# A hint for the jump back in the batch loop of attention, on four engines

**Trace summary.** One profiled execution on the slowest core, in us unless ns is written; L12 is line 12 of the kernel. 1 busy time (PEld: TensorE's weight loads), 2 busy tenths in 40 slices (PEclk: granted clock), 3 DMA queues, 4 the chain that ended last, 5 costly groups with the idle time before them and its releaser, 6 DMA issues. The chain is left out here.

```text
span 1463.0 us, 33960 instructions
## 1 busy us (share of the span) xinstructions
PE 1258.1 (86%) x8515; PEld 875.5 (60%) x8516; DVE 1093.3 (75%) x3360; ACT 857.3 (59%) x1851; POOL 495.0 (34%) x610
## 2 busy tenths in 40 slices
PE   4599699696996997969979958799999999999995
PEld 2377577575775875757757744444555555555553
DVE  4488688686885886868858854678888777777774
ACT  2788688686886886867868843443222333333332
POOL 2223233233232332332323301077841443344343
PEclk9699899898998998999989989999999999999998
DMA  5567587677685876775857784433672333333332
GB/s 163 166 203 253 176 261 227 199 237 225 193 262 161 254 234 195 235 247 169 271 176 237 233 261 168 143 112 125 212 185 62 57 54 54 57 56 55 54 57 29
DMA packets 211404, 245.65 MB, mean 168 GB/s; under 512 B 25177, under 2 KB 171361, under 8 KB 211265
## 3 DMA queue, kind: packets, MB, share of 16 engines
q1 hardware_dynamic: 193280, 210.18, 46.9%
q0 software_dynamic: 17984, 33.67, 10.6%
HBM read 128.62 MB, written 115.18 MB: 167 GB/s over the span
## 5 line engine op out<-in xcount | busy, mean ns | idle before, releaser
L1456 PE MATMUL ph<-W,xT 128*128 (+1 forms) x824 | 389.6, 596 | 0.0
L493 DVE COPY PT<-pT 128x384 f32<-128x384 f32 (+3 forms) x512 | 249.8, 488 | 99.9 <-PE pT L651 95.4
L371 ACT ACTIVATE S<-S,low 128x128 f32<-128x128 f32 (+3 forms) x515 | 288.5, 561 | 46.6 <-DVE low L486 34.8
L651 PE MATMUL pT<-ident,S 128*128 128x128 f32 x1280 | 242.6, 288 | 83.7 <-issue 68.0
L366 ACT ACTIVATE E<-pE 128x128 f32<-128x128 f32 (+3 forms) x532 | 227.8, 430 | 103.5 <-PE pE L639 100.4
L486 DVE CUSTOM_DVE_ANT_0 S<-pK,R 128x128 f32<-128x128 f32 (+3 forms) x516 | 247.3, 479 | 7.3 <-PE pK L644 5.6
L311 POOL TENSOR_SCALAR_AFFINE_SELECT R<-R 128x512 f32<-128x512 f32 x130 | 82.6, 635 | 457.0 <-DMA R<-rel 456.3
L651 PEld LDWEIGHTS pT<-ident,S 128*128 128x128 f32 x1280 | 149.5, 145 | 117.6 <-issue 65.8
L639 PE MATMUL pE<-er,qz 128*128 128x128 f32 (+3 forms) x532 | 181.4, 345 | 38.0 <-ACT E L366 30.9
L644 PE MATMUL pK<-kz,qz 128*128 128x128 f32 (+3 forms) x516 | 207.4, 403 | 0.3 <-DVE low L486 0.3
L1456 PEld LDWEIGHTS ph<-W,xT 128*128 128x128 f32 x824 | 141.5, 192 | 100.3 <-issue 100.3
(11 more groups left out here) (165 smaller groups left out, 1976.5 us busy)
## 6 DMA issues: line engine op xcount, KB each, us to landing
rel<-E SPq DMA_DIRECT2D x33, 1024.0 KB, 5.2
R<-rel SPq DMA_DIRECT2D x33, 1024.0 KB, 7.0
rel<-E SPq DMA_DIRECT2D x33, 768.0 KB, 4.1
R<-rel SPq DMA_DIRECT2D x33, 768.0 KB, 7.0
rel<-E SPq DMA_DIRECT2D x33, 512.0 KB, 4.5
R<-rel SPq DMA_DIRECT2D x33, 512.0 KB, 5.2
scratch<-in_L_ffn_w_dram SPq DMA_DIRECT2D x40, 256.0 KB, 3.7
xrow<-slot_rows SPq DMA_DIRECT2D x71, 128.0 KB, 2.0
```

The source lines that it names most:

```text
L371: nc.scalar.activation(s, s, ACT.Exp, bias=low[i][:, h:h + 1], scale=-1.0).then_inc(expd, 1)
L493: nc.vector.tensor_copy(PT[n % 2][:, h, 0:i + 1, :], place(n, h)[:, 0:i + 1, :]).then_inc(t_out, 1)
L651: last = nc.tensor.transpose(place(n, h)[:, j, :], S[i][:, h, j * P:(j + 1) * P], ident[:])
L1456: return nc.tensor.matmul(ph[k][:], xT[k][:, c, :], W13[:, e, c, at:at + F2], start=(c == 0), stop=(c == KD - 1))
```

**Old kernel.**

| | us |
|---|---|
| median of 3 runs | 1466.69 (1466.45 to 1470.71) |
| profiled execution: time / span | 1464.7 / 1463.0 |
| TensorE matmul busy | 1258.1 (86%), mean granted clock 0.951 |
| VectorE busy | 1093.3 (75%) |
| ScalarE busy | 857.3 (59%) |
| GpSimd busy | 495.0 (34%) |

**Task.**

```python
def attention_ref(query, key, value, Wq, bq, Wk, bk, Wv, bv, Er):
    q, k, v = ...                                  # projections, split in 16 heads of 16
    QEr = jnp.einsum('bhsd,ld->bhsl', q, Er)
    Srel = _skew(QEr)
    QK = jnp.einsum('bhsd,bhtd->bhst', q, k)
    attn = (QK + Srel) / math.sqrt(16)
    attn = softmax(where(causal, attn, -inf))
    return einsum('bhst,bhtd->bhsd', attn, v)      # heads put together again

x = x + tanh(g_xattn[0]) * attention_ref(_layernorm(x), ctx, ctx, ...)
x = x + tanh(g_ffn[0]) * ffn_ref(_layernorm(x), ...)
```

**Change tried.** Each of the four compute engines opened its batch loop with its own `Fori`. Now the loop is opened for that one engine with `hint_back_edge=True`: a branch hint instruction stands at the head of the body and names the compare-and-branch at the end of it and its target, the head. Bodies, trip counts and semaphores are as before, and SyncE's loop has no hint.

```diff
@@ gpsimd @@
-            with pool.Fori(0, BATCH) as b:
+            with nc.Fori(0, BATCH, engines=[mybir.EngineType.Pool], hint_back_edge=True) as b:
@@ scalar @@
-            with act.Fori(0, BATCH) as b:
+            with nc.Fori(0, BATCH, engines=[mybir.EngineType.Activation], hint_back_edge=True) as b:
@@ vector @@
-            with dve.Fori(0, BATCH) as b:
+            with nc.Fori(0, BATCH, engines=[mybir.EngineType.DVE], hint_back_edge=True) as b:
@@ tensor @@
-            with pe.Fori(0, BATCH) as b:
+            with nc.Fori(0, BATCH, engines=[mybir.EngineType.PE], hint_back_edge=True) as b:
```

**Effect.** New time over old: 0.9483, so faster.

| | before | after |
|---|---|---|
| median, us | 1466.89 (4 runs, 1466.45 to 1470.71) | 1392.57 (4 runs, 1392.37 to 1393.28) |
| ratio | | 0.9483, 95% interval 0.9470 to 0.9495 |
| span of the profiled execution, us | 1463.0 | 1391.0 |
| mean granted clock | 0.951 | 0.974 |

A forecast was written before the change was run, and what follows sets the result against it. The prediction took TensorE to set the pace within the batch loop. Its terms, 68 + 14 - 10 - 7 = 65 us, taken from 1466.7 us gave about 1402 us, range 1386 to 1437 us.

The forecast's parts named there:

- TensorE waits for the instructions at the loop head: At the batch loop's jumps back: seven TensorE waits no semaphore explains, 68.0 us in total, read as waiting for code.
- The other engines are not the cause: At the pause between passes: ScalarE starts the next pass at 159.65 us, then waits for TensorE; no separate size given.
- If the head is fetched ahead: At the batch loop's jumps back: the early hint gets the loop head fetched ahead, so most of 68.0 us goes.
- 14 us forecast as 2 us per boundary: Behind each pause: the granted clock of 0.53 slows TensorE; estimated gain 2 us per boundary, 14 us in all.
- 7 us taken off again for DMA traffic and a late fetch: At each boundary: DMA engines lose catch-up time and the fetch may be partly late; loss 1 us each, 7 us.
- Leaving the loop may cost one gap, about 10 us: At the loop's exit: the last pass's hint points the wrong way, possibly costing one similar gap, about 10 us.

**Why the forecast of about 1402 us held, and where its steps were off.**

**The main cause.** Between the passes of the batch loop TensorE stood still for 9.7 us on average, seven times, 68.0 us in all, and no semaphore released it. The wait was for its own code at the loop head: with the hint on the other three engines alone the kernel took 1467.9 us against 1467.8 before and kept 68.1 us of such gaps; with the hint on TensorE alone they were gone and the kernel took 1416.8 us. A second, shorter wait of the same kind lay hidden under it, on VectorE: 19.5 us in seven waits once TensorE no longer paused. With the hint on both the kernel took 1391.9 us, as with all four (1392.6 us). So about 51 us of the gain come with TensorE's hint, about 25 us more with VectorE's once TensorE has its own, and nothing is seen from ScalarE's and GpSimd's. Each hinted loop adds exactly eight instructions to the trace, one hint per pass, and the trace shows no other change of the loop.

**"TensorE waits for the instructions at the loop head": right.** Beside the times, the packets say it: TensorE's instruction queue moved 81 packets of 16 KB before and 11 after. The Trainium skill, "Runtime: NRT & Kernel Launch", section "Instruction fetch mechanics", says that a taken branch to a target outside the window held on chip must wait for that part of the code to be fetched; the trace of before agrees, with 9.7 us per jump. How the 9.7 us come about stays open: three of the 16 KB packets fall in the pause shown, the DMA engines are 0.82 busy in it, and no run varied that load.

**"The other engines are not the cause": the step that failed.** It holds for the pause as it was: with hints on the other three alone the pause stayed. It fails for what lay under it. It was read from ScalarE, which goes on 8 us before TensorE and needs no hint, and said of all. VectorE could not be read that way: its first work of a pass needs TensorE's, so its own wait was covered. With only TensorE hinted it stood still for 2.7 to 2.9 us at each jump, and the kernel took 1416.8 us. The forecast did not suffer, since the change hints VectorE too.

**"If the head is fetched ahead": the size was right, the picture not quite.** Nothing is fetched ahead for TensorE. Between 160 and 760 us its instruction queue moves no packet at all, against 62 before. With the hint only 5.5 us ahead of a jump that used to cost 9.7 us the time was 1392.8 us, with the same 11 packets in the whole execution. So the code of the whole body stays on the engine from pass to pass, and the hint keeps it from being fetched anew. That the jump without a hint throws the code away is the reading that the packet counts support; no trace looks inside the engine. The same section of the Trainium skill describes the engine's instruction memory as a FIFO that is refilled by sequential prefetch; the 600 us without a packet show a loop that runs from it again and again, and the measurement decides.

**The clock: 14 us forecast as 2 us per boundary, and 7 us taken off again for DMA traffic and a late fetch.** Before, the granted clock was 0.53 in the 5.6 us behind the pause; after, it is 1.00 there. From the first matmul of a pass to the first of its second unit TensorE took 5.13 us before (167.47 to 172.60) and takes 3.95 us now (157.80 to 161.75), which is 1.2 us at this boundary. Two waits on VectorE, 0.37 and 0.26 us, which TensorE now meets behind the jump, are in the 3.95 us; without them the slow clock alone comes to about 1.8 us, an estimate, close to the forecast 2 us. The fetch was not late: TensorE goes on within 0.04 us at each jump. Over the whole of attention 76.7 us were won, so 8.7 us beyond the 68.0 us of the pauses, where the forecast had 14 less 7, or 7 us net.

**"Leaving the loop may cost one gap, about 10 us": none was seen.** This is the term that put the forecast about 9 us too high. The profiled executions differ by 72.0 us: 68.0 of pauses and 8.7 behind them in attention, less 4.7 lost after attention (below), against the 65 us of the forecast. With nothing for the exit the forecast would have been 75 us, and the medians differ by 74.3 us. From TensorE's last matmul in the loop to its last transpose of attention it is 2.49 us both before (845.70 to 848.19) and after (769.03 to 771.52). One 16 KB packet moves behind the loop in both kernels. TensorE next waits for a small load of the experts' gate, 9.4 us before and 11.6 us after, so a late fetch there would be covered; whether it is late was not tried.

**Later losses.** By TensorE's last transpose of attention 76.7 us were won (848.19 against 771.52). Of this 2.2 us go at the gate load, for which TensorE waits 11.55 instead of 9.40 us. First before, then after:

```profile
848.19 0.30 PE L658 MATMUL pT<-ident,oT 128*128 128x128 f32 x1 [0.51 <-DVE oT L497]
857.89 0.38 PE L1412 MATMUL pY<-ident,gate_rows 8*128 8x8 f32 x2 [9.40 <-DMA gate_bias<-in_L_ffn_gate_b_dram]
```

```profile
771.52 0.30 PE L658 MATMUL pT<-ident,oT 128*128 128x128 f32 x1 [0.51 <-DVE oT L497]
783.38 0.37 PE L1412 MATMUL pY<-ident,gate_rows 8*128 8x8 f32 x2 [11.55 <-DMA gate_bias<-in_L_ffn_gate_b_dram]
```

SyncE issues that load later against the end of attention, 8.5 us behind it instead of 6.6: it first waits for the last loads of relative products, 4.3 us instead of 2.3. That the DMA engines no longer catch up in a pause would explain this; no run shows it. About 2.5 us more go in the experts' part, whose cause is open.

**What to carry to other kernels.**

An idle stretch of an engine that no semaphore ends ("issue"), once per pass of a long loop, can be the engine waiting for its own code, and a hint for the jump back can take it away whole: here 9.7 us per jump for one instruction. Try the hint on every engine with a long body, not only on the one whose wait shows, since a shorter wait on the next engine can lie under the longer one. Engines' gains do not add up: TensorE alone gave 51 us, the others alone 0, together about 75. Count the instruction queue's packets to see whether a body is being fetched again each pass.

**What the runs showed of the hardware.**

- TensorE's body can stay on the engine across passes, as the packets show: with a hint 11 packets of 16 KB in the whole execution and none between 160 and 760 us, without one 81 and 62.
- With VectorE's hint its wait at the jump falls from about 2.8 to 0.3 us, and the instruction queue of the engines other than TensorE moves one packet less per jump: 59 in the whole execution without any hint and 58 with TensorE's alone, 51 or 52 in every kernel with VectorE's. Which engines the packets that are left belong to is not shown.
- With the hint on TensorE alone, two waits of TensorE behind the jump, 1.96 and 0.65 us, were followed by a granted clock of 0.51 over 3.5 us. The four runs of this kernel lay between 1412.4 us at a mean clock of 0.970 and 1422.3 us at 0.959, while with the hint on TensorE and VectorE they stayed within 2 us.
